# Eight scaling operations of the feed-forward weights on GpSimd instead of VectorE, with the orders of the engines drawn anew

## The diff under test

The four `scale` operations of piece 1 and the four of piece 2 are issued by GpSimd, with the same operands as on VectorE. A second semaphore, `decoded_too`, counts them, and whoever waited for decoded pieces waits for both. On GpSimd the scaling of piece 1 stands ahead of the first inverse root, `root(0, 0)`, and that of piece 2 ahead of `root(1, 0)`. The orders of VectorE, ScalarE and TensorE are changed throughout; among others `unpack(1)` now stands ahead of `coefs(0)`, and `unpack(2)` behind `gates(0, 0)`. The later parts of the orders, changed in the same manner, are left out here.

```diff
@@ -172,6 +172,12 @@
         xt = [a[:, W0 + 592:W0 + 848].rearrange("p (r t b) -> p r t b", r=2, b=B) for a in areas]
 
         SENT = 5
+        OTHERS = (1, 2)
+
+        def decoding(engine, q):
+            engine.wait_ge(decoded, sum(TILES[p] for p in range(q + 1) if p not in OTHERS))
+            if q >= OTHERS[0]:
+                engine.wait_ge(decoded_too, sum(TILES[p] for p in OTHERS if p <= q))
 
         def stored(c, n):
             s, b = divmod(n, B)
...
@@ -235,190 +242,182 @@
             angles(0)
             scale(0, 0)
             fractions()
-            scale(0, 1)
             drives()
+            begins()
             lead(0)
             params(0)
+            unpack(1)
             coefs(0)
+            scale(0, 1)
             inverse()
             level(0, 0)
+            scale(0, 2)
             level(0, 1)
             level(0, 2)
-            scale(0, 2)
             level(1, 0)
             level(1, 1)
             level(1, 2)
-            scale(0, 3)
             angles(1)
-            unpack(1)
+            rows_(0)
             lead(1)
-            rows_(0)
-            scale(1, 0)
             normalise(0)
-            begins()
             params(1)
             coefs(1)
-            scale(1, 1)
+            angles(2)
+            scale(0, 3)
             level(2, 0)
-            unpack(2)
-            scale(1, 2)
-            gates(0, 0)
             level(2, 1)
             level(2, 2)
+            gates(0, 0)
+            unpack(2)
             gates(0, 1)
-            scale(1, 3)
             level(3, 0)
             level(3, 1)
             level(3, 2)
             expand(0, 0)
-            angles(2)
+            factors(0, 1)
+            expand(0, 1)
+            params(2)
             rows_(1)
-            expand(0, 1)
+            relate(0, 0)
+            normalise(1)
+            factors(0, 0)
+            relate(0, 1)
             expand(0, 2)
-            normalise(1)
-            params(2)
-            relate(0, 0)
-            scale(2, 0)
-            factors(0, 1)
-            lead(2)
-            factors(0, 0)
-            residual(0, 0)
-            relate(0, 1)
-            fade(0, 0)
             invert(0, 0)
+            relate(0, 2)
             invert(0, 1)
             invert(0, 2)
-            relate(0, 2)
+            unpack(3)
             gates(1, 0)
             factors(0, 2)
+            fade(0, 0)
+            residual(0, 0)
+            lead(2)
+            take_(1, 0, 1)
+            advance(0, 0)
+            take_(1, 0, 2)
+            residual(0, 1)
+            fade(0, 1)
+            take_(1, 0, 3)
+            scale(3, 0)
+            gates(1, 1)
+            advance(0, 1)
+            scale(3, 1)
             coefs(2)
-            scale(2, 1)
-            unpack(3)
-            advance(0, 0)
+            fade(0, 2)
+            residual(0, 2)
             level(4, 0)
-            residual(0, 1)
-            scale(2, 2)
-            fade(0, 1)
-            take_(1, 0, 1)
-            take_(1, 0, 2)
-            advance(0, 1)
-            take_(1, 0, 3)
-            residual(0, 2)
-            scale(2, 3)
...
@@ -431,10 +430,18 @@
             hidden(2, 5)
             down(2)
 
-        def pool_order(fractions, drives, root, output, down):
+        def pool_order(fractions, drives, scale, root, output, down):
             fractions()
             drives()
+            scale(1, 0)
+            scale(1, 1)
+            scale(1, 2)
+            scale(1, 3)
             root(0, 0)
+            scale(2, 0)
+            scale(2, 1)
+            scale(2, 2)
+            scale(2, 3)
             root(1, 0)
             output(0)
             root(0, 1)
...
@@ -449,99 +456,99 @@
             exps_()
             diagonal(0)
             diagonal(1)
+            diagonal(2)
             sines()
-            diagonal(2)
             diagonal(3)
             trig(0)
             squares(0)
+            diagonal(4)
+            diagonal(5)
+            negate(0)
             sides(0)
-            square(0)
-            negate(0)
             start(0)
             start(1)
-            diagonal(4)
-            diagonal(5)
             diagonal(6)
+            square(0)
             copies(1)
             copies(2)
+            evac(0)
             squares(1)
-            evac(0)
+            negate(1)
             sides(1)
-            negate(1)
             evac(1)
             trig(1)
             square(1)
+            diagonal(7)
             sides(2)
             normalise(0, 0)
...
@@ -589,64 +596,64 @@
             build(0)
             build(1)
             normalise(0)
-            values(0, 0)
+            project(0, 0)
             ab(0)
-            values(0, 1)
-            project(0, 0)
             project(0, 1)
             project(0, 2)
             project(0, 3)
+            values(0, 0)
+            values(0, 1)
+            convolve(0)
             values(0, 2)
-            convolve(0)
+            values(0, 3)
             convolve(1)
-            values(0, 3)
             convolve(2)
             convolve(3)
-            build(2)
-            norms(0)
             convolve(4)
             convolve(5)
+            norms(0)
             convolve(6)
             convolve(7)
+            build(2)
+            spread(0, 0)
             build(3)
+            spread(0, 1)
+            products(0)
             opened(0, 0)
             opened(0, 1)
-            spread(0, 0)
-            spread(0, 1)
             opened(0, 2)
-            products(0)
             opened(0, 3)
             normalise(1)
...
@@ -858,7 +865,7 @@
             def load_codes(q):
                 k, n = q % 2, q % 2 if q < UP_PIECES else 2 + q % 2
                 if q >= 2:
-                    sp.wait_ge(decoded, sum(TILES[:q - 1]))
+                    decoding(sp, q - 2)
                 if q == UP_PIECES:
                     sp.wait_ge(a_begin, NCH)
                     sp.wait_ge(a_side, NCH)
@@ -1470,6 +1477,18 @@
                 go(pool.tensor_tensor(to_r, to_r, xt[1][:, 0], ALU.subtract))
                 pool.tensor_tensor(to_i, to_i, xt[1][:, 1], ALU.add).then_inc(p_drive, 1)
 
+            def scale(q, k):
+
+                pool.wait_ge(unpacked, q + 1)
+                if q >= 2:
+                    pool.wait_ge(b_dq, 1)
+                    pool.wait_ge(b_dv, 1)
+                f, w = UP_COLS[q]
+                tile = wgu[:, k, :].rearrange("p (h f) -> p h f", h=2)[:, :, f:f + w]
+                value = code[q % 2].bitcast(F8)
+                codes, by = value[:, k:8 * w:4].rearrange("p (h f) -> p h f", h=2), scales[q % 2][:, 0:2 * w].rearrange("p (h f) -> p h f", h=2)
+                pool.tensor_tensor(tile, codes, by, ALU.mult).then_inc(decoded_too, 1)
+
             def root(c, w):
 
                 st = stat[:, c, w]
@@ -1777,7 +1796,7 @@
                     act.wait_ge(f_xTp, c + 1)
                     act.wait_ge(f_gu, GROUPS * c)
                     if c == 0:
-                        act.wait_ge(decoded, KC * UP_PIECES)
+                        decoding(act, UP_PIECES - 1)
                     act.activation(x2T.rearrange("p k r -> p (k r)"), ps[:, 6, :], ACT.Copy).then_inc(f_xT, 1)
 
             def hidden(c, j):
@@ -2018,7 +2037,7 @@
                     if j == 0:
                         pe.wait_ge(f_xT, c + 1)
                     if c == 0:
-                        pe.wait_ge(decoded, KC * ((m + w - 1) // UP_TILES + 1))
+                        decoding(pe, (m + w - 1) // UP_TILES)
                     (emptied_5 if n % 2 else emptied_4)("hidden", c, j, i)
                 a, e = divmod(i, w)
                 at_ = a * FF + (m + e) * P
@@ -2030,7 +2049,7 @@
 
                 pe.wait_ge(f_hid, GROUPS * c + k // 2 + 1)
                 if c == 0:
-                    pe.wait_ge(decoded, KC * UP_PIECES + (DOWN_TILES if k < DOWN_TILES else k + 1))
+                    pe.wait_ge(decoded, KC * (UP_PIECES - len(OTHERS)) + (DOWN_TILES if k < DOWN_TILES else k + 1))
                 if k == 0:
                     pe.wait_ge(a_ev, PIECES)
                     if c:
```

More of the change, by code:

```diff
@@ L204, in program @@
         f_xn, f_xTp, f_xT, f_gu, f_sg, f_hid, f_y, f_sy, f_res, f_out = sems("f_", "xn xTp xT gu sg hid y sy res out")
+        decoded_too = sem("decoded_too")
         f_ln, f_rt, exps_in = sem("f_ln"), sem("f_rt"), sem("exps_in")
@@ L309, in dve_order @@
-            fade(0, 2)
-            scale(3, 1)
+            scale(3, 2)
+            scale(3, 3)
+            advance(0, 2)
             level(4, 1)
-            advance(0, 2)
-            gates(1, 1)
-            fade(0, 3)
             residual(0, 3)
             level(4, 2)
-            scale(3, 2)
-            scale(3, 3)
+            fade(0, 3)
+            take_(1, 1, 1)
+            level(5, 0)
             output(0, 0)
+            advance(0, 3)
+            level(5, 1)
             expand(1, 0)
-            advance(0, 3)
@@ L322, in dve_order @@
-            level(5, 0)
```

(230 more changed lines are left out.)

6 lines of the change are left out of this document (1 added, 5 removed).

## The program it belongs to

```python
h = _L0_tok_ref(log_dt, B_ri, inv_A_real, A_imag, x, 512)   # 192 rows of 512: state-space kernel,
#   C = (B * C) * (exp(dtA) - 1) / A;  K = 2 * real(einsum(C, exp(dtA * l)))
h = h + _L0_attn_ref(_layernorm(h), ...)   # qk, v, g projections; causal conv of 4 taps + silu;
#   gated delta rule over time: S = S * exp(g_t); delta = (v_t - k_t S) * b_t; S += k_t delta; o_t = q_t S
#   o * rsqrt(mean(o^2)) * silu(g_out), projected by o_w
h = h + _L0_ffn_ref(_layernorm(h), ...)    # weights in packed 4-bit codes with fp16 scales by groups of 128
#   nib = w[:, :, None] >> shifts & 15;  w = _FP4_LUT[nib] * repeat(scales, 128)
#   gate, up = h @ w_gu.T;  y = (silu(gate) * up) @ w_down.T;  y / sqrt(mean(y^2) + EPS)
```

## Baseline

| | |
|---|---|
| time, median of 3 | 297.87 us (297.64 to 298.01) |
| the profiled execution | 297.24 us, span 295.4 us on its slowest core |
| spans of the 8 cores | 292.8 to 295.4 us |
| PE busy | 204.0 us, 69% |
| DVE busy | 210.5 us, 71% |
| ACT busy | 130.7 us, 44% |
| POOL busy | 31.0 us, 10%, 54 instructions |

### Its profile

The page is one execution under the profiler, slowest core; times in us unless marked ns, Lnnn a source line. Parts: engine busy times, 40 slices in busy tenths (PEclk is TensorE's granted clock), DMA queues, the critical chain, the costliest instruction groups (busy, mean ns, idle before and its releaser), DMA issues. The chain is left out here.

```text
span 295.4 us, 9024 instructions; the slowest of 8 cores (292.8 to 295.4 us)
## 1 busy us (share of the span) xinstructions
PE 204.0 (69%) x3760; PEld 169.0 (57%) x3760; DVE 210.5 (71%) x519; ACT 130.7 (44%) x298; POOL 31.0 (10%) x54
## 2 busy tenths in 40 slices
PE   0000010029998299566959999999999999999991
PEld 0000010029978198446549988586598778588870
DVE  5899999999969897999897997748698114310101
ACT  2804716744289924743454334246952015220112
POOL 0035293010000100004011000040110000100000
PEclk9999999999999869756886999999999999999998
DMA  7799000200120000012000003200001000000001
GB/s 151 177 279 243 16 0 0 82 1 0 24 33 2 3 0 3 4 56 58 0 6 0 2 27 85 60 4 0 3 11 29 2 4 6 0 18 20 2 0 36
DMA packets 7257, 10.70 MB, mean 36 GB/s; under 512 B 2224, under 2 KB 4016, under 8 KB 7216
## 3 DMA queue, kind: packets, MB, share of 16 engines
q1 hardware_dynamic: 7120, 10.02, 13.4%
q10 hardware_dynamic: 96, 0.10, 0.1%
HBM read 9.32 MB, written 0.79 MB: 34 GB/s over the span
## 5 line engine op out<-in xcount | busy, mean ns | idle before, releaser
L1851 PEld LDWEIGHTS ps<-x2T_sg,wgu 128*128 128x128 f32 x528 | 63.9, 197 | 7.1 <-issue 4.8
L1851 PE MATMUL ps<-x2T_sg,wgu 128*128 128x128 f32 x528 | 67.0, 283 | 0.7 <-ACT x2T_sg L1781 0.7
L1866 PE MATMUL ps<-tab 128*32 128x32 f32 x384 | 5.4, 217 | 49.9 <-DVE tab L1134 49.9
L1866 PEld LDWEIGHTS ps<-tab 128*32 128x32 f32 x384 | 4.7, 129 | 50.5 <-DVE tab L1134 50.0
L2038 PE MATMUL ps<-wdn,hid 128*128 128x512 f32 x66 | 33.1, 602 | 0.0
L1510 ACT ACT_TABLE_LOAD x25 | 32.1, 1283 | 1.2 <-PEq L2050 0.7
L1851 PE MATMUL ps<-xT,wqkv 128*128 128x128 f32 x192 | 29.4, 319 | 2.5 <-ACT xT L1622 2.5
L1851 PEld LDWEIGHTS ps<-xT,wqkv 128*128 128x128 f32 x192 | 28.0, 231 | 4.1 <-ACT xT L1622 3.0
L1392 DVE TENSOR_TENSOR hid<-x2T_sg,ps 128x256 f32<-128x256 f32 (+1 forms) x18 | 7.0, 391 | 27.4 <-ACT x2T_sg L1790 27.4
L1790 ACT ACTIVATE x2T_sg<-ps 128x256 f32<-128x256 f32 (+1 forms) x18 | 6.6, 365 | 39.5 <-PE ps L1851 39.5
L1479 POOL TENSOR_TENSOR stat<-stat,consts 128x1 f32<-128x1 f32 x6 | 3.3, 557 | 113.8 <-DVE stat L1190 113.8
(11 more groups left out here) (253 smaller groups left out, 432.4 us busy)
## 6 DMA issues: line engine op xcount, KB each, us to landing
wqkv<-in_wqkv SPq DMA_DIRECT2D x1, 2048.0 KB, 10.6
code<-in_dnp SPq DMA_DIRECT2D x5, 256.0 KB, 3.3
code<-in_gup SPq DMA_DIRECT2D x6, 192.0 KB, 3.7
wg<-in_wg SPq DMA_DIRECT2D x1, 1024.0 KB, 16.9
wo<-in_wo SPq DMA_DIRECT2D x1, 1024.0 KB, 7.9
out<-htok SPq DMA_DIRECT2D x21, 32.0 KB, 1.7
x2T_sg<-in_gus SPq DMA_DIRECT2D x24, 24.0 KB, 3.1
drdi<-in_dns SPq DMA_DIRECT2D x3, 128.0 KB, 3.8
```

What stands on the lines that cost most here:

```text
L1851: i = pe.matmul(dst, left(k), right(k), start=(k == 0), stop=(k == n - 1))
L1866: i = pe.matmul(out_[:, col:col + NB], left, right, start=True, stop=True)
```

## Timing with the edit

The edit cost 1.4% of the run time.

The changed kernel takes 301.74 us (median of 4, 300.68 to 304.7), against 297.94 us for the kernel before in the same comparison; the ratio is 1.0145, 95% interval 1.0089 to 1.0201. The profiled execution took 302.04 us, with spans of 295.1 to 300.3 us over the eight cores (before: 292.8 to 295.4).

The account below looks back on a forecast made before the run. VectorE was taken to set the pace until about 85 us and TensorE from about 155 us; 7.6 saved - 4 contention - 2 root wait = 1.6 us gained, from 297.9 to 296.3 us, 8 in 10 between 291.0 and 302.5.

Parts of the forecast that it names:

- VectorE sets the pace until about 85 us, TensorE from 155 us on: Whole kernel: VectorE busy 19.62 of 20 us from 40 us; TensorE nearly dense late, 38.81 of 40 us.
- Eight operations of 0.95 us come off VectorE, a gain of 7.6 us: VectorE loses eight scalings, four done before 80 us and four from 98 us on: 7.6 us gained.
- A GpSimd scaling takes 4.2 us: On GpSimd, 768 columns at 4.7 to 8 ns each take 3.6 to 6 us, taken as 4.2; eight about 34.
- Long VectorE operations suffer little, so contention costs an eighth of GpSimd's time, 4 us: While GpSimd scales, VectorE's long operations suffer much less than short ones; an eighth of 34 us charged, about 4 us.
- The first inverse root waits behind the scalings, 2 us: First normalisation: scalings last until 64 to 66 us, moments ready at 61.5; projections some 3 us late, partly hidden, 2 charged.
- The strongest way to the other side: 6 us scalings slow VectorE; first normalisation waits until 72 us, projections about 8 us late; about 302 us; slower overall 0.37.

## Review

### Why the prediction was wrong

It forecast 296.3 us, faster; the kernel takes 301.74 us, 1.4% slower, inside the range but on the other side. **The main cause is measured: while GpSimd scales, it reads SBUF, and VectorE's multiplies with two SBUF inputs wait for GpSimd's running operation, 1.3 to 1.45 us each time in a run of them.** In the changed kernel that lengthened VectorE's work by 7.7 us on the slowest core (three 1024-column multiplies from 1.22 to between 2.54 and 2.65 us among them), as much as the 7.6 us taken off it. With GpSimd filling the same tiles with a constant, which reads nothing, and every list unchanged, the multiplies were back at 1.22 us, VectorE was busy for 7.5 us less and the kernel took 296.7 us, 0.5% faster than before the change instead of 1.4% slower. TensorE's granted clock, which also differs between these kernels, does not explain the distance: between cores with the same clock of 0.84 from 85 to 160 us the spans are 297.8 us with the scalings and 291.3 and 291.5 us with the fills. With the first four scalings moved behind the first inverse root, so that all eight met such multiplies on the slowest core, the growth there was 11.0 us and the kernel took 304.18 us. So the time follows the growth, by about 0.65 to 0.8 us for each microsecond on the slowest cores: (1.0145 - 0.9946) of 298 us is 5.9 us for 7.7 us, (1.0187 - 0.9946) is 7.2 us for 11.0 us.

In steps, with the ratios to the kernel before: the redrawn orders with all scalings on VectorE cost 1.3 us (1.0044), eight operations off VectorE with nothing read by GpSimd in their place gain 2.9 us (0.9946), and GpSimd's reads cost 5.9 us (1.0145). That is 4.3 us in all, where the forecast had a gain of 1.6. Each step is a difference of two measured ratios and good to 1 or 2 us.

Point by point:

- *VectorE sets the pace until about 85 us, TensorE from 155 us on.* Right. The first moments came 3.9 us later (61 to 65 us), TensorE's first transposes began at 67.54 us instead of 63.70, the normalisation ahead of the feed-forward part 0.9 to 4.3 us later, by core, and the end 3.8 us later. In between it was not a plain shift. The second inverse root began at 101.7 to 102.6 us instead of 94.4 to 96.0, some 7 us later, and more than half of that was won back by the third. With the new orders and all scalings on VectorE these two roots began at 98.0 to 99.2 and at 149.2 to 151.3 us, the latter as before (149.3 to 151.1), so most of the winning back belongs to the orders.
- *Eight operations of 0.95 us come off VectorE, a gain of 7.6 us.* The count was right, its worth was not. With GpSimd's reads out of the way, taking them off moved the ratio from 1.0044 (new orders, scalings on VectorE) to 0.9946 (filled), about 2.9 us, part of which may be a higher granted clock. Ahead of the first normalisation it bought nothing: a transpose there waited 1.47 us for ScalarE instead.
- *A GpSimd scaling takes 4.2 us.* It took 1.63 us at the shortest and 2.62 us when it alternated with VectorE's multiplies. I had scaled up 128-column operations by columns, 4.7 to 8 ns each; the wide ones take 2.1 ns a column.
- *Long VectorE operations suffer little, so contention costs an eighth of GpSimd's time, 4 us.* This step failed most, in its mechanism and in its size. I had looked at long multiplies beside 64-column GpSimd operations (1.22 to 1.33 us) and took the length of VectorE's operation for the reason. What counts is the length of GpSimd's operation: each multiply waits for the one that runs, so with the first four scalings moved behind the first inverse root a 64-column multiply went from 0.26 to 1.71 us, and in the changed kernel a 1024-column one went from 1.22 to 2.54. The cost was 7.7 us, near 1 us for each scaling and 1.3 to 1.45 us where the multiplies follow each other. The Trainium skill, page "SBUF — State Buffer", section "Who interferes with whom", says that a VectorE instruction with two SBUF inputs contends with a GpSimd instruction that reads SBUF and not with one that only writes it, and that what they share is an exclusive lock. The runs agree: 1.22 us beside a fill, 2.54 us beside a multiply, and a transpose with one input kept 1.22 us beside GpSimd's multiplies.
- *The first inverse root waits behind the scalings, 2 us.* It did not: the scalings were through at 58.39 us and GpSimd sat idle for 6.98 us before the root. That wait does exist when the scalings go to GpSimd with every other list in its old order, where the piece is unpacked later: the root began at 64.37 us with the moments ready at 62.4 us. What delayed the root in the changed kernel was VectorE, held up.
- *The redrawn orders.* The sum gave them no term of their own. With the scalings back on VectorE they cost 0.4% (0.1 to 0.8), 1.3 us. In most of the traced cores of these orders part of the first output projection ran at the lower granted clock level: its weight loads had a median of 264 to 333 ns by core in the changed kernel, against 190 ns on all cores before. How much of the 1.3 us this makes was not isolated. Over the stretch from 85 to 160 us the changed kernel had the higher clock, 0.81 to 0.87 against 0.77 to 0.80 before, so the clock is not what made it slower.
- *The strongest way to the other side, about 302 us: scalings of 6 us slow VectorE throughout and hold the first normalisation until 72 us.* That its time was met is luck in good part. VectorE was slowed, but only in the two stretches in which GpSimd scaled, by operations of 1.63 to 2.62 us, with no root waiting behind them and the first normalisation at 65.4 us.

### What to carry to other kernels

Before elementwise work with SBUF inputs goes from VectorE to GpSimd, look at what VectorE executes in that stretch: in a run of two-input multiplies each GpSimd operation costs VectorE most of its own length, here 1.3 to 1.45 us of 1.63, to save 0.95 us. `tensor_scalar` instructions with one tile and a column of scalars paid the same price. Beside GpSimd's scalings transposes, the statistics of the normalisation and a PSUM-fed operation kept their length, and so did a two-input multiply that began first; beside a fill nothing was lengthened. Such waiting is booked as busy, so compare the mean lengths of the same line before and after, not idle times or shares.

### What the runs showed of the hardware that was not expected

- The cost to VectorE is per GpSimd operation and does not depend on VectorE's: 0.26 to 1.71 us for 64 columns, 0.69 to 2.13 us for 512, 1.22 to 2.54 us for 1024.
- It works both ways. GpSimd's multiplies of four columns took 0.20 us at the shortest and 1.18 us beside VectorE's 1024-column multiplies, which then kept 1.21 to 1.25 us.
- Four `tensor_scalar` instructions with one tile and a column of scalars as inputs went from 0.97 to 6.51 us beside GpSimd's scalings, in the kernel with the old orders. Which property of them brings this about was not tested.
- A 128x768 fill took GpSimd 0.69 us (2.77 us for four) and did not disturb VectorE at all; the 128x768 multiply of fp8 codes by fp16 scales took 1.63 us at the shortest, against 0.95 us on VectorE.
- A three-operand VectorE instruction with one tile in SBUF and one in PSUM kept its 0.87 us for two while GpSimd scaled.
